# A decoder layer: setup order with tile 2's gate ahead of the first down product, and the first weight panel in two column halves

**Trace summary.** The page is one execution under the profiler, slowest core; times in us unless marked ns, Lnnn a source line. Parts: engine busy times, 40 slices in busy tenths (PEclk is TensorE's granted clock), DMA queues, the critical chain, the costliest instruction groups (busy, mean ns, idle before and its releaser), DMA issues.

```text
span 560.5 us, 9009 instructions
## 1 busy us (share of the span) xinstructions
PE 531.6 (95%) x3188; PEld 456.8 (81%) x3188; DVE 385.1 (69%) x939; ACT 267.2 (48%) x496; POOL 111.6 (20%) x286
## 2 busy tenths in 40 slices
PE   4999889999999999989889999999999999989995
PEld 4888778888888888978778998889988899868763
DVE  2668774766768585875665767866577766878855
ACT  3576426253442626424924565345654455545631
POOL 6010103022130304001412031220312202221211
PEclk9999899999999999999999999999999999999999
DMA  8840020000000004703100001000000000000001
GB/s 247 270 164 2 5 71 2 0 1 1 1 1 1 0 1 154 222 2 129 60 1 1 1 1 39 20 2 19 2 2 19 1 1 21 1 20 2 20 0 39
DMA packets 15311, 21.66 MB, mean 39 GB/s; under 512 B 4952, under 2 KB 5464, under 8 KB 15264
## 3 DMA queue, kind: packets, MB, share of 16 engines
q1 hardware_dynamic: 15104, 21.06, 11.5%
q0 software_dynamic: 160, 0.01, 0.2%
HBM read 18.96 MB, written 2.10 MB: 38 GB/s over the span
## 4 chain that ended last, share of the span: by engine, by line
PE 85%; DVE 7%; issue 3%; ACT 2%; DMA 2%; POOL 1%; DVEq 0%; SPq 0%; POOLq 0%; ACTq 0%
PE ps L638 14%; PE ps L640 13%; PE ps L639 13%; PE ps L908 8%; PE ps L884 8%; PE ps L652 5%; PE ps L894 4%; PE ps L725 4%; PE ps L726 3%; PE ps L738 3%; PE ps L716 2%; DMA setup_d<-in_L_attn_w_gate 2%; PE ps L794 2%; PE ps L841 1%; PE ps L865 1%
## 5 line engine op out<-in xcount | busy, mean ns | idle before, releaser
L1183 ACT ACTIVATE attn_p<-attn_d 128x512 f32<-128x512 f32 x64 | 40.2, 628 | 69.6 <-DVE attn_d L1576 69.6
L638 PE MATMUL ps<-ffn_w,ffn_x 128*128 128x512 f32 (+1 forms) x192 | 73.0, 380 | 0.0
L640 PE MATMUL ps<-ffn_w,ffn_x 128*128 128x512 f32 (+1 forms) x192 | 71.1, 370 | 0.0
L639 PE MATMUL ps<-ffn_w,ffn_x 128*128 128x512 f32 (+1 forms) x192 | 71.0, 370 | 0.0
L884 PE MATMUL ps<-attn_d 128*128 128x256 f32 x256 | 66.8, 383 | 0.5 <-POOL attn_d L547 0.5
L1567 DVE TENSOR_REDUCE smax<-ps 128x8 f32<-128x512 f32 x64 | 44.0, 687 | 29.1 <-PE ps L884 28.5
L1126 ACT ACTIVATE lbT<-ffn_mag,tneg 128x1376 fp8e4<-128x1376 f32 x32 | 46.2, 1442 | 18.1 <-POOL tneg L528 17.1
L908 PE MATMUL ps<-attn_vx,attn_d 128*128 128x66 f32 x384 | 49.4, 271 | 2.6 <-DVE attn_rows L1602 2.1
L884 PEld LDWEIGHTS ps<-attn_d 128*128 128x128 f32 x256 | 45.1, 190 | 7.9 <-issue 2.4
L908 PEld LDWEIGHTS ps<-attn_vx,attn_d 128*128 128x128 f32 x384 | 46.6, 192 | 4.4 <-issue 3.2
L1576 DVE TENSOR_TENSOR attn_d<-ps,smax 128x512 f32<-128x512 f32 x64 | 44.2, 691 | 2.2
(11 more groups left out here) (245 smaller groups left out, 1189.2 us busy)
## 6 DMA issues: line engine op xcount, KB each, us to landing
setup_d<-in_L_attn_w_gate SPq DMA_DIRECT2D x2, 1024.0 KB, 8.1
out<-attn_d SPq DMA_DIRECT2D x8, 256.0 KB, 2.0
attn_m<-in_ctx SPq DMA_DIRECT2D x6, 256.0 KB, 3.2
setup_d<-in_L_attn_w_up SPq DMA_DIRECT2D x1, 1024.0 KB, 13.9
setup_a<-in_L_attn_w_up SPq DMA_DIRECT2D x1, 1024.0 KB, 16.3
setup_h<-in_L_attn_w_down SPq DMA_DIRECT2D x1, 1024.0 KB, 14.0
setup_a<-in_L_attn_w_down SPq DMA_DIRECT2D x1, 1024.0 KB, 5.1
xs<-in_x SPq DMA_DIRECT2D x1, 1024.0 KB, 6.5
```

Source lines behind the costliest of these rows:

```text
L638: mm(dst, a[1], b[0], start=first, stop=False)
L639: mm(dst, a[0], b[1], start=False, stop=False)
L640: return mm(dst, a[0], b[0], start=False, stop=last)
L1183: nc.scalar.activation(pr[g % 2], sub[g % 2], ACT.Exp).then_inc(sm["exp_done"], 1)
```

**Old kernel.**

| | before |
|---|---|
| time, median of 3 runs | 561.24 us (560.45 to 561.96) |
| the profiled execution's own time | 562.25 us |
| its span in the profile | 560.5 us |
| TensorE matmul busy | 531.6 us, 95% |
| TensorE weight load busy | 456.8 us, 81% |
| VectorE busy | 385.1 us, 69% |
| ScalarE busy | 267.2 us, 48% |
| GpSimd busy | 111.6 us, 20% |
| the chain that ended last | TensorE 85%, VectorE 7%, issue 3%, ScalarE 2%, DMA 2% |

**Computes.**

```python
def attn_ref(x, w_gate, w_up, w_down):            # x: 16 x 64 x 512, I = 1376
    s = silu(einsum('bsh,ih->bsi', x, w_gate))
    _, idx = top_k(-abs(s), I // 2)               # the 688 smallest of each row
    s = s with those set to 0
    s = s * einsum('bsh,ih->bsi', x, w_up)
    return einsum('bsi,hi->bsh', s, w_down)

x = layernorm(x + attn_ref(x, w_gate, w_up, w_down))
x = layernorm(x + xattn_ref(x, ctx, ctx, Wq, bq, Wk, bk, Wv, bv, interference, amp, Wo, bo))
x = layernorm(x + ffn_ref(x, W_base, b_base, W_router, lora_A, lora_B))   # top-2 LoRA experts
```

**Patch.** The first panel of w_gate is loaded by two transfers, left and right column halves, with a semaphore each. The first gate product follows panel 0 at once and waits for each unit's low part separately; the panels and products of tile 0 are woven in another order, and some units and the turned activations of tile 0 use other banks. After tile 1's up product TensorE turns tile 3's rows and computes tile 2's gate product before it turns tile 0's activations; tile 2's up product stands behind tile 0's down product. ScalarE does all four counts of tiles 1 and 2 before the copies of the turned activations, and one Silu on a single column before all else. VectorE has x_lo(2) before the end of tile 0's search, and x_lo(3) and the evaluation of tile 1's counts before h_lo(0).

```diff
--- before.py
+++ after.py
@@ -243,7 +243,7 @@
 
         def turned_bank(t, g):
 
-            return ps[:, g, :]
+            return ps[:, g if t else 3 + g, :]
 
         score_ps = [ps[:, 0, :], ps[:, 1, :]]
         ptr_ps = [ps[:, 2, :], ps[:, 3, :]]
@@ -253,7 +253,7 @@
 
 
         names = """
-            x_first x_second x_third x_rest bias_rows small_loaded pool_const ints_up blk_done bias_mm bias_done unit_mm unit_act unit_dve
+            x_first first_right x_second x_third x_rest bias_rows small_loaded pool_const ints_up blk_done bias_mm bias_done unit_mm unit_act unit_dve
             ctx_loaded0 ctx_loaded1 out_stored0 out_stored1 xT_mm xT_done gate_mm silu_done mag_done up_mm
             prod_done masked bad_seen flag_summed hT_mm hT_done hT_low down_mm y1_done v1_done r1_done x1_done x1T_mm
             x1T_done x1T_lo cT_mm cT_done cT_lo aT_mm aT_done aT_lo x2T_lo xT_lo o_mm y2_done v2_done r2_done
@@ -362,6 +362,7 @@
         GATE_UP = range(0, unit_end[5])
         GATE, UP = range(0, unit_end[2]), range(unit_end[2], unit_end[5])
         DOWN = range(unit_end[5], unit_end[8])
+        UP_LAST = range(unit_end[4], unit_end[5])
         DOWN_PANELS = [range(unit_end[n - 1], unit_end[n]) for n in (6, 7, 8)]
         REST = range(unit_end[8], len(units_all))
         NUNITS = len(units_all)
@@ -373,6 +374,10 @@
         REST_BANKS = (0, 1, 2, 3, 0, 1, 2, 3, 5, 3, 4, 5, 3, 4, 5, 3, 4, 5, 3, 5, 3, 4, 2)
 
         def bank_of(u):
+            if u in UP_LAST:
+                return (4, 5, 7, 6)[u - UP_LAST[0]]
+            if u in DOWN_PANELS[2]:
+                return (7, 3, 4)[u - DOWN_PANELS[2][0]]
             if u in GATE_UP or u in DOWN:
                 return (3, 4, 5, 7)[u % 4]
             return REST_BANKS[u - REST[0]]
@@ -429,7 +434,11 @@
                 if n == 9:
                     sp.wait_ge(sm["up_mm"], NT)
                 for dst, src in loads:
-                    sp.dma_start(dst, src).then_inc(stage_sem[slot_no[n]], 16)
+                    if n == 0:
+                        sp.dma_start(dst[:, :, 0:D // 2], src[:, :, 0:D // 2]).then_inc(stage_sem[slot_no[n]], 16)
+                        sp.dma_start(dst[:, :, D // 2:D], src[:, :, D // 2:D]).then_inc(sm["first_right"], 16)
+                    else:
+                        sp.dma_start(dst, src).then_inc(stage_sem[slot_no[n]], 16)
                 if n == 5:
                     sp.dma_start(xs[:, 1, :], xf[P:2 * P, :]).then_inc(sm["x_second"], 16)
                 if n == 7:
@@ -645,6 +654,8 @@
                     n, (mms, _, rows, cols), _, _ = units_all[u]
                     if u == (unit_end[n - 1] if n else 0):
                         pe.wait_ge(stage_sem[slot_no[n]], stage_count[n])
+                    if u == KC // 2:
+                        pe.wait_ge(sm["first_right"], 16)
                     bank = bank_of(u)
                     if any(bank_of(v) == bank for v in range(which[0] if first is None else first, u)):
                         pe.wait_ge(*evac_of(last_in(bank, u)))
@@ -659,7 +670,9 @@
                     pe.wait_ge(sm["xT_lo"], 1)
                 if t == 2:
                     pe.wait_ge(sm["bias_done"], 2)
-                if t >= 3:
+                if t == 3:
+                    pe.wait_ge(sm["xT_lo"], 3)
+                if t >= 4:
                     pe.wait_ge(sm["y1_done"], t - 2)
                 for c in range(KC):
                     ins = nc.tensor.transpose(M0[:, c * P:(c + 1) * P], xs[:, t, c * P:(c + 1) * P], ident[:])
@@ -673,6 +686,8 @@
             def gate_part(t, n):
                 cols = slice(n * 512, min(I, n * 512 + 512))
                 for c in range(KC):
+                    if t == 0 and n == 0:
+                        pe.wait_ge(*evac_of(c))
                     ins = mm3(gate_ps[:, cols], [v[:, c, :] for v in xT2[t % 2]], [v[:, c, cols] for v in wg2],
                               c == 0, c == KC - 1)
                 if n == 2:
@@ -688,14 +703,14 @@
                 if n == 2:
                     ins.then_inc(sm["up_mm"], 1)
 
-            def gate_up(t):
+            def gate(t):
 
                 pe.wait_ge(sm["xT_lo"], t + 1)
                 pe.wait_ge(sm["silu_done"], t)
                 for n in range(3):
                     gate_part(t, n)
-                if t + 1 < NT:
-                    x_turn(t + 1)
+
+            def up(t):
                 pe.wait_ge(sm["prod_done"], t)
                 for n in range(3):
                     up_part(t, n)
@@ -704,7 +719,9 @@
 
             def h_turn_down(t, beside=()):
 
-                if t + 1 < NT:
+                if t == 0:
+                    pe.wait_ge(sm["prod_done"], 2)
+                elif t + 1 < NT:
                     pe.wait_ge(sm["silu_done"], t + 2)
                 pe.wait_ge(sm["masked"], t + 1)
                 for g in range(3):
@@ -715,7 +732,7 @@
                         m = min(P, I - i0)
                         ins = nc.tensor.transpose(bank[0:m, r * P:(r + 1) * P], prod[t % 2][:, i0:i0 + m], ident[:])
                     ins.then_inc(sm["hT_mm"], 1)
-                pe.wait_ge(sm["xT_lo"], min(t + 3, NT))
+                pe.wait_ge(sm["xT_lo"], 4 if t == 0 else min(t + 3, NT))
                 if t >= 1:
                     pe.wait_ge(sm["y1_done"], t)
                 for c in range(IC):
@@ -726,9 +743,10 @@
                     mm(M0[:, :], hT2[0][0:m, c, :], wdT2[0][0:m, c, :], start=False, stop=False)
                     if beside:
                         beside[c]()
-                    if t == 0 and c == 2:
-                        pe.wait_ge(sm["prod_done"], 2)
-                        panel_units(8)
+                    if t == 0 and 2 <= c <= 4:
+                        if c > 2:
+                            pe.wait_ge(sm["hT_low"], c - 2)
+                        turn_units(DOWN_PANELS[2][c - 2:c - 1], 0)
                     if t == 0 and c == 7:
                         pe.wait_ge(*evac_of(DOWN[-1]))
                 for c in range(IC):
@@ -746,26 +764,26 @@
 
             x_turn(0)
             panel_units(0)
+            pe.wait_ge(sm["xT_lo"], 1)
+            gate_part(0, 0)
             panel_units(1)
-            pe.wait_ge(sm["xT_lo"], 1)
-            panel_split(0)
-            gate_part(0, 0)
             panel_units(2)
             panel_split(1)
             gate_part(0, 1)
             panel_units(3)
-            panel_units(4)
             panel_split(2)
             gate_part(0, 2)
-            panel_units(5)
-            x_turn(1)
-            pe.wait_ge(*evac_of(last_in(3, len(GATE_UP))))
+            panel_units(4)
+            pe.wait_ge(*evac_of(last_in(3, unit_end[4])))
             panel_split(3)
             up_part(0, 0)
-            interference_blocks()
-            pe.wait_ge(*evac_of(last_in(4, len(GATE_UP))))
+            panel_units(5)
+            pe.wait_ge(*evac_of(last_in(4, unit_end[5])))
             panel_split(4)
             up_part(0, 1)
+            pe.wait_ge(*evac_of(last_in(6, unit_end[5])))
+            x_turn(1)
+            interference_blocks()
             pe.wait_ge(*evac_of(last_in(5, len(GATE_UP))))
             panel_split(5)
             up_part(0, 2)
@@ -782,11 +800,17 @@
             for n in range(3):
                 pe.wait_ge(*evac_of(last_in(3 + n, unit_end[7])))
                 up_part(1, n)
-            for t in range(NT):
-                if 2 <= t + 1 < NT:
-                    gate_up(t + 1)
-                if t < NT - 1:
-                    h_turn_down(t)
+            x_turn(3)
+            gate(2)
+            h_turn_down(0)
+            up(2)
+            h_turn_down(1)
+            for t in range(3, NT):
+                gate(t)
+                if t + 1 < NT:
+                    x_turn(t + 1)
+                up(t)
+                h_turn_down(t - 1)
 
 
             def turn4(bank, src, done):
@@ -1145,10 +1169,12 @@
                                                bias=bias[:, 2 * half_ + f:2 * half_ + f + 1])
                 ins.then_inc(sm[done], 1)
 
+            act.wait_ge(sm["pool_const"], 1)
+            nc.scalar.activation(re[:, 0:1], ident[:, 0:1], ACT.Silu)
             x_evac(0)
             units_hi(act, GATE_UP)
+            silu(0)
             x_evac(1)
-            silu(0)
             for i in range(COUNTS):
                 count(0, i)
             units_hi(act, DOWN_PANELS[0])
@@ -1156,10 +1182,15 @@
             for t in range(NT):
                 if t + 1 < NT:
                     silu(t + 1)
-                    if t + 2 < NT:
+                    if t + 2 < NT and t != 1:
                         x_evac(t + 2)
                     count(t + 1, 0)
                     count(t + 1, 1)
+                if t < 2:
+                    count(t + 1, 2)
+                    count(t + 1, 3)
+                if t == 0:
+                    x_evac(3)
                 if t == NT - 1:
                     act.wait_ge(sm["up_mm"], NT)
                     units_hi(act, WK)
```

(13 more changed lines are left out.)

**Predicted.** The prediction took the kernel as bound first by weight panels, then by TensorE with two holes. Setup 1.9 us plus holes 5.6 us less 0.5 us of new waits gave 7.0 us gained: 554.3 us, range 552.0 to 557.5.

**After the run.** The edit cost 1.0% of the run time.

| | before | changed |
|---|---|---|
| time, median | 561.57 us (560.45 to 561.96, 4 runs) | 567.82 us (564.69 to 569.30, 4 runs) |
| ratio to before, 95% interval | | 1.010 (1.007 to 1.0129) |
| the profiled execution's own time | 562.25 us | 568.66 us |
| its span | 560.5 us | 566.8 us |
| TensorE matmul busy | 531.6 us | 535.1 us |

The change made the kernel 1.0% slower, where 1.2% faster was forecast. Ten later runs of the changed kernel gave 564.59 us, against 562.05 us before (ratio 1.0047, 1.0021 to 1.0073), so the size of the loss differs between the two sets of runs, and both show a loss.

A forecast was written before the change was run, and what follows sets the result against it.

The forecast's parts named there:

- the setup: Start through tile 1's up product: halves start units about 1.5 us earlier; 2.7 us gained on tile 0's up product, 1.9 remain.
- the two holes: TensorE's waits for tile 0's mask and for a sum: 3.5 us idle; filling them, with clock effects, removes 5.6 us.
- the lower clock behind the first: After the first hole, TensorE's lower clock costs 0.9 us on 11 transposes and 1.2 us on six products.
- new waits: At the down product, now behind four counts and VectorE's count evaluation: 0.5 us lost.
- Behind this, TensorE is full: From the start of tile 1's transposes, 92.42 us, the gain of 7.0 us should carry to the end.
- copies that come late behind counts: Slower-kernel rival: tile 0's turned rows evacuated late, down product waits 7.7 us; with delayed panels 563 us; chance of slower 0.04.
- transfers in halves delay the panels: Same slower-kernel rival, at the weight panels: halves of 1 KB rows delay them by 1 us; chance of slower 0.04.
- The flag of tile 0: End of VectorE's threshold search, 59.05 us before, moves less than TensorE's work; TensorE waits about 0.8 us for it.

**Why the prediction was wrong.**

**The main cause.** The changed kernel took 567.82 us where 561.57 was measured before. It computes tile 2's gate product early, so tile 2's four counts are asked for while GpSimd still waits for tile 0's variance, which stands ahead of tile 2's thresholds in GpSimd's order. ScalarE waits 7.39 us for the first threshold, does all four counts, and only then copies out tile 1's turned activations; TensorE stands idle 5.67 us ahead of tile 1's down product and does its first nine matmuls at half clock (0.43 us apart in place of 0.23, 1.8 us in all). From tile 1's transposes to the last third of its down product the changed kernel needs 13.98 us where 6.50 were needed before, 7.5 us more. With only GpSimd's order turned (tile 2's thresholds first, all four counts still ahead of the copies) this stretch took 6.48 us and the kernel 558.76 us, ratio to before 0.9937 (0.9899 to 0.9975). With only two of the counts put back behind the copies it took 7.97 us and the kernel 560.04 us. The new setup order, a loss of its own, comes on top of this.

**The whole difference.** Between the two profiles the span grew by 6.3 us, where a gain of 7.0 was forecast. The first w_down panel (panel 6) was turned 4.7 us later, the stretch from there to tile 1's transposes was 5.6 us shorter, the down product behind them 7.5 us longer, and the rest 0.3 us shorter. So the forecast missed by 13.3 us, of which 7.5 us are tile 1's down product and 6.6 us the setup (1.9 us gained by forecast, 4.7 us lost). In a second, later profile of the changed kernel the span grew by 1.9 us: panel 6 came 0.6 us later and the down product's stretch was 7.2 us longer. The loss at the down product is there each time; that of the setup varies.

**Filling the two holes: the mechanism right, the size in part by luck.** The prediction took 5.6 us for two waits of TensorE and the lower clock behind the first, less 0.5 us of new waits. From panel 6 to tile 1's transposes the time fell from 48.52 to 42.90 us, by 5.6 us, in both profiles of the changed kernel. The down product of tile 0, behind four counts and VectorE's evaluation, had no wait of its own for the copies, so the 0.5 us did not come. The two waits were 3.5 us, as taken. The clock was priced at 2.1 us, partly from the durations of overlapping rows; from start to start the eleven transposes took 1.76 us where tile 1's took 1.38, and the six products 2.47 us where tile 1's took 1.46, which makes 1.4 us. Another 0.7 us, which the prediction did not count, came from the turning of the second w_down panel: from the last product ahead of it to the first behind it 2.61 us passed before and 1.91 us after.

**"Behind this, TensorE is full": the step that failed most.** The start of tile 1's transposes was taken as the mark that carries to the end, since TensorE was full behind it. That held before the change (13.99 of 14 us busy from 84 to 98 us and 14.00 from 98 to 112), but not in the changed kernel (8.71 us from 84 to 98). The same move that was judged for tile 0, counts ahead of the copies, was also made for tile 2 and tile 1, where a threshold depends on GpSimd and GpSimd on VectorE's previous tile. The prediction did price copies that come late behind counts, at 7.7 us, but at tile 0 and as an outcome of 4 in 100; it came at tile 1 and cost 7.5 us.

**The setup: forecast as 1.9 us gained, and a loss.** The half panel did land early: the first units started at 5.18 us in place of 7.07, the first gate product at 10.07 in place of 15.56. Up to the end of tile 0's up product the lead was 1.1 us in one profile of the changed kernel and 3.7 us in the other (39.31 us before, 38.20 and 35.65 after), where 2.7 was forecast. The first gate product explains 1.5 of the 2.6 us between the two: from its start to panel 1's units it took 4.4 us in the first profile, with its first eight matmuls some 0.43 us apart, and 2.9 us in the other, with them 0.23 us apart. What was missed stands behind it: the interference matmuls (eight small products of the second stage's interference input) and the turn of tile 1's rows now come behind the second third of the up product, VectorE's chain of small operations and the low part of tile 1's rows behind those, and TensorE waits 2.39 us for them, ahead of the folded biases (small products that need both), and then works at half clock for a while. From the end of the up product to panel 6 TensorE needed 4.4 us before, and 10.3 and 8.7 us in the two profiles of the changed kernel. The prediction's own rival, that transfers in halves delay the panels, does not show in TensorE's waits: those for the w_gate transfers were 4.0 us before, and 1.7 us in each profile of the changed kernel. The setup part put alone into the kernel before gave 564.99 us, ratio 1.0054 (1.0025 to 1.0082). So it is a loss by itself; that the wait for the biases makes it is read from the traces, and not shown: with the interference matmuls moved ahead the wait fell only to 0.98 us and the kernel took 565.24 us against 564.59 for the changed one.

**The flag of tile 0.** The flag is the last result of VectorE's search for tile 0's threshold. The prediction let it come about a microsecond earlier than 59.05 us and TensorE wait 0.8 us for it. It came at 62.48 us in the first profile, because VectorE itself had waited for the folded biases (2.21 us) and for the copies of panels 6 and 7, and at 58.32 us in the second. TensorE was later still and did not wait for it in either, so the 0.8 us did not come. The four counts of tile 0 ended at 43.81 us, as before (44.02), although the early Silu had removed the table load of 1.28 us that ScalarE did at 31.33 us in the kernel before: the copy of tile 1's rows now stood between tile 0's magnitudes and its first count. The Trainium skill, ScalarE: Activation LUTs, section What ACT_TABLE_LOAD costs, gives 1283 ns for the load itself, and the trace agrees with 1.28 us.

**The parts do not add.** The setup part alone costs 2.9 us (564.99 against 562.05), and the whole change on the same chip 2.5 us (564.59). So the second part, tile 2's gate ahead of the first down product, brought nothing measurable: 5.6 us gained, and 7.2 us lost again one tile later. Which piece of the setup part costs the 2.9 us, the order of panels and products, the late interference matmuls or the moved copy of tile 1's rows, was not tested apart.

**What to carry to other kernels.**

When work of a later tile is moved forward on one engine, follow its results through every in-order queue they pass: here a tiny operation on an engine busy 20% of the span, ordered behind an older tile's statistics, held back counts, copies and a product for 5.67 us. A wait must be looked for at each tile whose order changes, not only at the hole that is being filled; the mark that is taken to carry to the end should lie behind the last of them. A queue order that did no harm in the old schedule has to be moved along with the work: turning two operations on GpSimd made the same change 0.6% faster than the kernel before.

**What the runs showed of the hardware.**

TensorE's clock fell to its lower level, 1.2 GHz for 2.4 GHz, behind the waits of 1.98, 2.39 and 5.67 us looked at here, and not behind two of 1.49 and 1.50 us (tile 1's down product with two counts put back; the sum ahead of the turn at 83.97 us in the kernel before). How long it stayed there differed between executions of the same instructions. Behind the same wait of 2.39 us ahead of the folded biases the granted clock of the changed kernel was 0.96 and 0.80 in the stretches 28 to 42 and 42 to 56 us in one profile, and in the other (seventh number of each row):

```profile
28.00:42.00 14.00, 11.41 (x65) 9.86 (x64) 9.28 (x28) 10.81 (x16) 2.72 (x10) 0.91 0.37 117
42.00:56.00 14.00, 14.00 (x83) 12.25 (x83) 12.51 (x19) 7.39 (x13) 0.32 (x2) 0.97 0.01 2
```

With only two levels, 1 and 0.5, each part below 1 stands for twice its share of the 14 us, which makes 28 x (0.04 + 0.20) = 6.7 us at the lower clock against 28 x (0.09 + 0.03) = 3.4 us. With the interference matmuls moved ahead that wait is 0.98 us, and there was no lower clock behind it (1.00 and 1.00); with GpSimd's order turned as well it is 0.99 us, and there was:

```profile
28.00:42.00 14.00, 12.81 (x75) 10.96 (x74) 9.25 (x25) 8.96 (x13) 2.37 (x9) 0.93 0.48 161
42.00:56.00 14.00, 14.00 (x81) 12.24 (x81) 11.32 (x21) 8.65 (x15) 0.34 (x1) 0.94 0.01 2
```

So the price of the same wait varies by some 1.6 us of work from run to run. The clock can also fall where there was no wait: with only the interference matmuls moved ahead, the granted clock was 0.89, 0.50 and 0.76 in the three stretches of 2 us from 544 to 550 us, though TensorE had been busy all of the 4 us before, and the changed kernel's second profile has 1.00 there; the rest of the kernel behind tile 1's down product took 1.4 us longer. At the start of the program the granted-clock column does not show the lower pace: it is 1.00 up to 14 us in the changed kernel's first profile, while the matmuls from 10.07 us on stand 0.43 us apart, as they do elsewhere at the lower level. Such differences may be part of why nine of ten runs of the changed kernel spread over 563.12 to 568.68 us while 23 of the kernel before stayed within 560.34 to 564.21; this link was not tested.
